# Second layer of a graph network: kept score blocks used as transposed probabilities instead of being transposed back

### Which function is being tuned?

```python
h = x @ edge_w
e = h @ h.T                                  # symmetric
e = jnp.where(adj > 0, e, NEG_BIG)           # adj is not symmetric
edge_att = jax.nn.softmax(e, axis=1)
combined_att = node_att * edge_att
support = x @ weight
output = adj * combined_att @ support
```

### Which lines change?

A row now masks, exponentiates and transposes only its own blocks. A block that a later row needs is kept with that row's transposed mask already added (a second mask load, from the transposed adjacency; VectorE does the addition). In the later row it is used as it lies, as transposed probabilities: VectorE takes the maximum over the kept blocks element by element, TensorE transposes the 128 x 128 result so that VectorE can finish the maximum, TensorE spreads the negated row maximum across partitions, VectorE adds it to the kept blocks, ScalarE applies the exponential and makes the high part, and GpSimd makes the low part. The sum of a row comes from two columns of ones beside `support`, and the high part is multiplied with the high and the low part of `support` in two products instead of one. The addition of the bias to x on GpSimd comes later. The additions in the diff's core are, in order, the programs of SyncE, GpSimd, ScalarE, VectorE and TensorE:

```diff
+            for i in range(NT):
+                if i + 1 < NT:
+                    if i + 1 < HALF:
+                        load_mask(i + 1, 1)
+                        load_mask_t(i + 1, 0)
+                    if i >= 1:
+                        sp.wait_ge(o_ready, i)
+                        sp.dma_start(out_v[i - 1], o_sb[:, (i - 1) % 2, :]).then_inc(out_stored[(i - 1) % 2], 16)
+                    load_mask_t(i + 1, 1)
+                    if i + 2 < NT:
+                        load_mask(i + 2, halves(i + 2)[0])
...
+            for i in range(1, NT):
+                for q in range((i + 3) // 4):
+                    j0, j1 = kept_chunk(i, q)
+                    pool.wait_ge(khi_ready, chunk_count(i, q))
+                    nc.gpsimd.tensor_tensor(pt_lo[:, j0:j1, :], kept_column(i, j0, j1),
+                                            pt_hi[:, j0:j1, :].bitcast(f32), ALU.subtract).then_inc(klo_ready, 1)
...
+            def kept_exp(i, q):
+                w = kept_column(i, *kept_chunk(i, q))
+                act.wait_ge(sub_ready, chunk_count(i, q))
+                nc.scalar.activation(w, w, ACT.Exp).then_inc(kexp_ready, 1)
+            def kept_hi(i, q):
+                j0, j1 = kept_chunk(i, q)
+                act.wait_ge(kexp_ready, chunk_count(i, q))
+                act.wait_ge(quarter_done, 4 * (i - 1) + q + 1)
+                nc.scalar.copy(pt_hi[:, j0:j1, :], kept_column(i, j0, j1)).then_inc(khi_ready, 1)
...
+                n = i + 1
+                quarters = list(own_quarters(i))
+                chunks = (n + 3) // 4 if n < NT else 0
+                if i > 0:
+                    kept_hi(i, (i + 3) // 4 - 1)
+                for q in quarters[:2]:
+                    transposed_hi(i, q)
+                if n < HALF:
+                    make_mask_t(n, 0)
+                    make_mask(n, 1)
+                    make_mask_t(n, 1)
+                for q in quarters[2:]:
+                    transposed_hi(i, q)
+                if i == 0:
+                    act.wait_ge(vneg_s, 1)
...
+                if n < NT:
+                    exp_own(n)
                 if i + 2 < NT:
-                    make_mask(i % 2, 16 * (i // 2 + 2))
-                if i + 1 < NT:
-                    exp_row(i + 1, (i + 1) % 2)
+                    make_mask(i + 2, halves(i + 2)[0])
+                for q in range(chunks):
+                    kept_exp(n, q)
+                    if q > 0:
+                        kept_hi(n, q - 1)
+                if n >= HALF - 1 and n + 1 < NT:
+                    make_mask_t(n + 1, 1)
...
+            def keep_half(i, h):
+                k0, k1 = kept_span(i, h)
+                if k0 < k1:
+                    dve.wait_ge(mask_t_ready, kept_count(i, h))
+                    w = (mask_t0, mask_t1)[h]
+                    if h == 1:
+                        last = nc.vector.tensor_tensor(
+                            kept[:, k0 - HALF:, i, :], strips[:, k0 * P:k1 * P].rearrange("p (t n) -> p t n", n=P),
+                            w[:, 0:k1 - k0, :], ALU.add)
+                    else:
+                        for k in range(k0, k1):
+                            last = nc.vector.tensor_tensor(kept_column(k, i, i + 1).squeeze(1),
+                                                           strips[:, k * P:(k + 1) * P], w[:, k - k0, :], ALU.add)
+                    last.then_inc(kept_ready, 1)
+            def column_maxima(i):
+                if 2 <= i < NT:
+                    dve.wait_ge(kept_ready, kept_count(i - 1, i // HALF))
+                    nc.vector.tensor_reduce(col_max[:, :], kept_column(i, 0, i).rearrange("p j n -> p n j"), AX.X,
+                                            ALU.max).then_inc(colmax_ready, 1)
...
+                m0, m1 = (0, 2) if i == 0 else (0, 3) if i < HALF else (1, 3)
+                if i > 0:
+                    dve.wait_ge(colt_done, i)
+                    nc.vector.tensor_reduce(row_max3[:, i % 2, 2:3], ps[:, row_bank(i), 0:P], AX.X, ALU.max
+                                            ).then_inc(cmr_ready, 1)
+                    dve.wait_ge(cmr_ready, i)
+                dve.wait_ge(em_ready, half_count(i, 1))
+                nc.vector.tensor_reduce(neg_max[:, i % 2:i % 2 + 1], row_max3[:, i % 2, m0:m1], AX.X, ALU.max,
+                                        negate=True).then_inc(nmax_ready, 1)
...
+            def kept_minus_max(i, q):
+                j0, j1 = kept_chunk(i, q)
+                w = kept_column(i, j0, j1)
+                dve.wait_ge(mbc_done, i)
+                nc.vector.tensor_tensor(w, w, ps[:, row_bank(i), 0:P].unsqueeze(1).broadcast_to([P, j1 - j0, P]),
+                                        ALU.add).then_inc(sub_ready, 1)
...
                                         node_att[:, i:i + 1], ALU.is_lt, ALU.mult).then_inc(rf_ready, 1)
+                dve.wait_ge(quarter_done, 4 * i + 4)
+                nc.vector.reciprocal(row_rsum[:, s:s + 1], ps[:, 6 + s, D:D + 1]).then_inc(rr_ready, 1)
...
+            for i in range(NT):
+                n = i + 1
+                quarters = list(own_quarters(i))
+                chunks = (n + 3) // 4 if n < NT else 0
+                if i > 0:
+                    if i == 1:
...
+                    finish_row(i - 1)
+                if n < HALF:
+                    masked_half(n, 0)
+                    keep_half(n, 0)
+                for q in quarters[:2]:
+                    transposed_lo(i, q)
+                if n < NT:
+                    masked_half(n, 1)
+                    row_maximum(n)
+                for q in quarters[2:]:
+                    transposed_lo(i, q)
+                if n < NT:
+                    keep_half(n, 1)
...
+                for q in range(chunks):
+                    kept_minus_max(n, q)
+                column_maxima(n + 1)
...
-                    for j in range(4 * c, min(4 * c + 4, i)):
-                        t = j - 4 * c
-                        last = nc.tensor.transpose(ps[:, c, t * P:(t + 1) * P], kept_strip(j, i, i + 1).squeeze(1),
-                                                   ident[:, :])
...
+                else:
+                    pe.wait_ge(colmax_ready, i - 1)
+                    found = col_max[:, :]
...
+                nc.tensor.transpose(ps[:, row_bank(i), 0:P], found, ident[:, :]).then_inc(colt_done, 1)
...
+                pe.wait_ge(nmax_ready, i + 1)
+                nc.tensor.transpose(ps[:, row_bank(i), 0:P], neg_max[:, i % 2:i % 2 + 1].broadcast_to([P, P]),
+                                    ident[:, :]).then_inc(mbc_done, 1)
...
+            def quarter_products(i, q):
...
+                if 4 * q < i:
+                    pe.wait_ge(klo_ready, chunk_count(i, q))
+                if 4 * q + 4 > i:
+                    pe.wait_ge(ptlo_ready, own_quarter_count(i, q))
+                for j in range(4 * q, 4 * q + 4):
+                    o = ps[:, 6 + i % 2, :]
+                    nc.tensor.matmul(o[:, 0:DX], pt_hi[:, j, :], s_hi[:, j, :], start=(j == 0), stop=False)
+                    nc.tensor.matmul(o[:, 0:D], pt_hi[:, j, :], s_lo[:, j, :], start=False, stop=False)
+                    last = nc.tensor.matmul(o[:, 0:DX], pt_lo[:, j, :], s_hi[:, j, :], start=False,
+                                            stop=(j == NT - 1))
+                last.then_inc(quarter_done, 1)
...
+                n = i + 1
+                quarters = list(own_quarters(i))
+                if n < HALF:
+                    score_half(n, 0)
+                    pe.wait_ge(p_ready, i + 1)
+                    for q in quarters[:2]:
+                        transpose_quarter(i, q)
+                    score_half(n, 1)
+                    for q in quarters[2:]:
+                        transpose_quarter(i, q)
+                else:
+                    if n < NT:
+                        score_half(n, 1)
+                    pe.wait_ge(p_ready, i + 1)
+                    for q in quarters:
+                        transpose_quarter(i, q)
+                    if n < NT:
+                        column_maximum(n)
+                for q in range(4):
+                    quarter_products(i, q)
+                    if n < NT and q == (1 if n < HALF else 0):
+                        spread_maximum(n)
```

More of the change, by code:

```diff
@@ L39, in build_two_graph_blocks @@
     HALF = NT // 2
-    KEPT_A = 56
+    NAT = 3
     SLOPE = 0.01
@@ L68, in build_two_graph_blocks @@
         minus_half = sb("minus_half", [P, NT])
-        w1_raw = sb("w1_raw", [P, KD, 2 * D + 2])
-        bgc_bc = sb("bgc_bc", [P, D])
         bias_bc = sb("bias_bc", [P, D])
-        gate_bias = sb("gate_bias", [P, 2])
         wait_cell = sb("wait_cell", [P, 1])
+        early = ExitStack()
         l0 = ExitStack()
-        with l0:
+        with early, l0:
+            z_sb = sb("z_sb", [P, ZR, GT, D], f32, early)
+            stage_hi = sb("stage_hi", [P, 2, KD, GN], f32r, early)
+            stage_lo = sb("stage_lo", [P, 2, KD, GN], f32r, early)
```

(231 more changed lines are left out.)

88 lines of the change are left out of this document (18 added, 70 removed).

### What does the profiler show before the change?

The page is one execution under the profiler, slowest core; times in us unless marked ns, Lnnn a source line. Parts: engine busy times, 40 slices in busy tenths (PEclk is TensorE's granted clock), DMA queues, the critical chain, the costliest instruction groups (busy, mean ns, idle before and its releaser), DMA issues.

```text
span 428.3 us, 7153 instructions
## 1 busy us (share of the span) xinstructions
PE 397.8 (93%) x2832; PEld 370.9 (87%) x2832; DVE 296.8 (69%) x583; ACT 261.7 (61%) x348; POOL 36.5 (9%) x49
## 2 busy tenths in 40 slices
PE   0199999999999999999996989999999999999996
PEld 0189999999999999999885878888888888889985
DVE  1478469998999699799699654545555555555663
ACT  0334478887878687684372665656665666666541
POOL 0231001001000004001037000000000000000000
PEclk9999999999999999999998999999999999999999
DMA  6836003544253333000031023322332222333000
GB/s 185 256 105 192 2 0 100 157 140 142 61 176 112 98 98 98 0 2 2 0 135 64 0 99 110 112 109 101 110 113 89 100 107 112 116 136 118 12 14 24
DMA packets 18362, 39.68 MB, mean 93 GB/s; under 512 B 2592, under 2 KB 7968, under 8 KB 16288
## 3 DMA queue, kind: packets, MB, share of 16 engines
q1 hardware_dynamic: 8800, 22.55, 14.9%
q0 software_dynamic: 8448, 16.78, 13.3%
q10 hardware_dynamic: 1088, 0.00, 0.1%
HBM read 37.23 MB, written 2.10 MB: 92 GB/s over the span
## 4 chain that ended last, share of the span: by engine, by line
PE 86%; DVE 6%; issue 5%; ACT 2%; POOL 0%; DVEq 0%; POOLq 0%; ACTq 0%
PE ps L226 19%; PE ps L969 14%; PE ps L867 7%; PE ps L868 7%; PE ps L973 7%; PE ps L882 7%; PE ps L884 7%; PE ps L883 7%; PE ps L956 7%; PE ps L940 3%; PE ps L825 2%; DVE em L520 1%; DVE stage_lo L527 1%; DVE z_sb L520 1%; DVE hh_lo L711 1%
## 5 line engine op out<-in xcount | busy, mean ns | idle before, releaser
L969 PE MATMUL ps<-s_hl,pt_hi 128*128 128x512 f32 x256 | 93.1, 402 | 0.0
L460 ACT CAST pt_hi<-ps 128x512 fp32r<-128x512 f32 x64 | 34.7, 589 | 65.4 <-PE ps L956 65.3
L882 PE MATMUL ps<-ab_hi,e_hi 128*128 128x258 f32 x256 | 72.4, 283 | 0.0
L883 PE MATMUL ps<-ab_lo,e_hi 128*128 128x256 f32 x256 | 72.1, 282 | 0.0
L884 PE MATMUL ps<-ab_hi,e_lo 128*128 128x258 f32 x256 | 72.1, 281 | 0.0
L973 PE MATMUL ps<-s_hl,pt_lo 128*128 128x256 f32 x256 | 69.3, 281 | 0.0
L867 PE MATMUL ps<-ab_hi,adj_ring 128*128 128x258 f32 x256 | 61.7, 282 | 0.0
L868 PE MATMUL ps<-ab_lo,adj_ring 128*128 128x258 f32 x256 | 61.7, 282 | 0.0
L969 PEld LDWEIGHTS ps<-s_hl,pt_hi 128*128 128x128 f32 x256 | 48.2, 188 | 10.3
L735 DVE CUSTOM_DVE_ANT_0 em<-ps,mask 128x1024 f32<-128x1024 f32 x32 | 39.0, 1219 | 20.8 <-issue 19.1
L973 PEld LDWEIGHTS ps<-s_hl,pt_lo 128*128 128x128 f32 x256 | 48.1, 188 | 0.7
(11 more groups left out here) (116 smaller groups left out, 728.9 us busy)
## 6 DMA issues: line engine op xcount, KB each, us to landing
adj_ring<-in_adj_t_dram POOLq DMA_DIRECT2D x16, 1024.0 KB, 5.5
mask<-in_adj_dram SPq DMA_DIRECT2D x16, 1024.0 KB, 4.8
x_sb<-in_x_dram SPq DMA_DIRECT2D x4, 512.0 KB, 9.5
out_dram<-o_sb SPq DMA_DIRECT2D x16, 128.0 KB, 1.7
w_raw<-in_L_gnn_W_sa_dram SPq DMA_DIRECT2D x1, 256.0 KB, 4.6
a_bc<-in_L_gnn_a_sa_dram SPq DMA_DIRECT2D x1, 256.0 KB, 6.6
w_raw<-in_L_gnn_W_gcnb_dram SPq DMA_DIRECT2D x1, 256.0 KB, 7.9
w_raw<-in_L_gnn_edge_w_dram SPq DMA_DIRECT2D x1, 256.0 KB, 5.1
```

Of the source, the lines that this page charges most:

```text
L882: nc.tensor.matmul(ps[:, t, 0:DX], hi, ab_hi[:, j, 0, 0:DX], start=(j == 0), stop=False)
L883: nc.tensor.matmul(ps[:, t, 0:D], hi, ab_lo[:, j, 0, 0:D], start=False, stop=False)
L969: return nc.tensor.matmul(ps[:, 6 + i % 2, :], pt_hi[:, j, :], s_hl[:, j, :, :], start=(j == 0), stop=(j == NT - 1))
```

### What were the times without the change?

| | |
|---|---|
| median of 3 | 428.45 us |
| profiled execution, its own time | 429.95 us |
| its span | 428.3 us |
| granted TensorE clock, mean | 0.996 of full |
| busy in the whole span: TensorE, VectorE, ScalarE, GpSimd | 93%, 69%, 61%, 9% |
| busy in 300 to 400 us (100 us of rows): TensorE, VectorE, ScalarE, GpSimd | 100.0, 58.6, 61.0, 0.0 us |
| eight-block transposes that open rows 1 to 6 | at 264.05, 276.60, 288.58, 300.34, 311.86, 323.38 us |
| the same for rows 13, 14 and 15 | at 399.76, 409.57, 418.09 us |
| GpSimd addition of 128 x 1024 | 2.40 us |
| issue of one DMA by SyncE | 0.33 us |
| VectorE, first to last small operation of a row's factor, then one 128 x 256 update | 412.34 to 412.87 us, 0.48 us |

### Did it help?

New time over old: 1.0817, so slower.

The kernel takes 463.05 us after the change (median of 4 executions, 462.07 to 464.65), beside 428.38 us before: a ratio of 1.0817, 95% interval 1.0785 to 1.0848. It is slower by 34.7 us, where 4.6 us were forecast and at most 14 allowed for.

A forecast was written before the change was run, and what follows sets the result against it. TensorE bounded the second layer before; afterwards an ordered loop over the transposed mask load was to bound rows 7 to 13. 428.4 + 13 - 5.5 + 1 = 437 us, taken as 433 for overlap, range 419 to 442.

The forecast's parts named there:

- the plain count of TensorE's work: Whole kernel: 26.1 us of transposes go, 3.3 for maxima and 2 for products come, giving 408 us.
- this loop: Rows 7 to 13: mask load after a finished row, ScalarE, VectorE's maximum, TensorE's wait; about 12.6 us a row.
- 413 us as the outcome if TensorE set the pace: Second layer, strongest other side: loop closes faster, rows at TensorE's pace, removed transposes show; about 413 us, faster 0.25.
- the size of the loop: Rows 7 to 13: about 12.6 us a row against about 10.7 now, so seven rows lose some 13 us.
- The landing of the load: Transposed mask load in the loop: lands in 2.4 us, between 1.7 for 128 KB and 4.8 for 1 MB.
- The three quarters of products behind the maximum: End of the loop on TensorE: spread of the maximum and the other three quarters of products, 4.6 us.
- everything else in the loop: Loop's other terms: finish 1.1, issue 0.7, mask 0.6, high parts 1.2, low parts 0.6, masking 0.8, maximum 0.6 us.
- terms might overlap: Final sum: several loop terms may overlap more than counted, so 437 us was lowered to 433.
- The early rows: Rows 0 to 6 save about 3 us by fewer transposes; first rows may lose 1 to later bias addition.
- The last rows: Row 14 saves about 1.5 us, the last row with its tail 1.

### Why was the prediction right about the direction and wrong about the size?

**The main cause.** The change made the load of each further transposed mask wait, in SyncE's program, behind the store of a finished row. ScalarE, working in order, waited for that mask before it made the next row's high parts; VectorE needed these before it took the following row's maximum; and TensorE needed that maximum after a quarter of its products. Rows 7 to 13 thus took 105.3 us instead of 72.8. With nothing but the load moved ahead of the store they took 69.6, and the kernel 421.2 us instead of 463.05.

**What was right.** The prediction named this loop, link by link, against the plain count of TensorE's work, by which fewer transposes would give 408 us. That count was sound as a count: with the load moved and the bias added earlier TensorE was busy for 377.4 us instead of 397.8, 20.4 less, and 20.8 were counted. The prediction also named 413 us as the outcome if TensorE set the pace, and that kernel took 412.5; this agreement is partly luck. In its profile rows 7 to 13 are only 3.1 us shorter than before the change, with TensorE idle for 7.7 of them, and rows 1 to 6 only 1.3. Row 0 ends 6.9 us earlier, through gains ahead of the rows that the prediction did not have, and the last two rows are 6.2 us shorter.

**The step that failed: the size of the loop.** It was put at 12.6 us a row, and measured 15.0 on the mean of seven rows; a row before the change took 10.4, not the 10.7 assumed. So the seven rows lost 32.5 us and not 13. Two terms were too small.
- The landing of the load was taken as 2.4 us, between a store of 128 KB (1.7) and a load of 1 MB (4.8). The seven loads of 448 down to 64 KB took 4.60, 3.79, 4.06, 3.73, 3.33, 2.67 and 1.99 us in the chain of waits, 3.45 on the mean. The next mask load was issued 0.5 us behind each of them on the same queue; whether that slowed them was not tried. The Trainium skill, "DMA: Bandwidth & Descriptors", section "Anatomy of one DMA — SWDGE (gpsimd) path", gives a fit of about 2.0 us plus bytes over 436 GB/s for another issuing path. By it the 64 KB load takes an estimated 2.15 us, near the 1.99 of the trace; the 320 KB load takes an estimated 2.8, where the trace has 4.06, and the measurement decides.
- The three quarters of products behind the maximum were counted at full clock, 4.3 us. Between the ends of rows 8 and 9 they took 6.7 (382.95 to 389.6), more than half of them 0.21 us apart instead of 0.12, at a granted clock of 0.50. TensorE had stood idle for 4.8 us just before. Over rows 7 to 13 its granted clock was 0.81 of full; with the load moved it was 1.00, and the same work kept it busy for 61.5 us instead of 74.2. Of the 35.7 us won there, 12.7 were busy time of TensorE, the clock's part, and 23.0 waiting.

In the row that took 16.0 us these two terms came to 4.1 and 6.8 us (with the spread of the maximum) against 2.4 and 4.6; everything else in the loop came to 5.2 against 5.6, shorter parts making up for a longer masking.

Having counted 437 us, the prediction then lowered it to 433, because terms might overlap; it gave no row for that, and the range ended at 442.

**The early rows.** They were to save 3 us and lose 1 to the later bias addition. Row 0 ended 0.6 us later and rows 1 to 6 lost 7.2. GpSimd stood idle for 7.2 us between its reduction and the first addition, and row 0 waited 7.5 us for that addition; with the additions between the reductions the kernel was 8.1 us faster. The loss in rows 1 to 6 is mostly the same loop at work earlier. Counted between the issues of the stores they took 71.8 us before the change and 79.0 after it, 72.2 with the load alone moved, 76.8 with the bias alone moved and 70.5 with both.

**Gains it did not see.** The late bias addition left VectorE alone while it normalised: four operations took 1.4 us instead of 6.3, and in the kernel before, that order alone made 5.8 us (some of which may be a shorter gap at the start). And the change ends GpSimd's program with an ordinary operation; in the kernel before, that alone was worth 3.7 us. They hid part of the loss: row 0 ended only 0.6 us late in spite of its wait of 7.5. The two were not tried together.

**The last rows.** Rows 14 and 15 were to win 2.5 us and won 5.7; they have few own blocks and no further transposed mask to wait for, which is read from the program; no run took it apart.

**Rivals.** Too much work on GpSimd is out as the cause: with its subtractions all but removed the kernel still took 459.1 us. Too much work on VectorE is out as well: with the load moved it had the same operations to do in rows 7 to 13, and they were 35.7 us shorter. What limits these rows once the loop is gone is open. TensorE is then busy for 61.5 of 69.6 us and VectorE for 60.4, with its maximum over kept blocks (2.3 to 3.7 us a row) as its largest piece; no run took that piece away.

### What carries over to other kernels?

When work moves to engines that run in order, follow one whole lap of their waits: which load is issued behind which store, who waits for it in front of other work, and where the bottleneck engine meets the result. A load whose buffer is free must not stand behind the wait of an unrelated store; here one such line cost 41.9 us and turned a gain into a loss. Where a wait leaves TensorE idle, the cost is the wait and the slower products behind it. And when work is moved out of a stretch, look also at what the engines left behind in it gain.

### What did the runs show of the hardware that was not expected?

- **GpSimd and VectorE.** GpSimd's additions of 128 x 1024 slowed VectorE's tensor-scalar operations (128 x 256 from SBUF, four in 6.26 us against 1.37), but its subtractions, beside the last 1.6 us of VectorE's reduction, hardly slowed that (2.69 us with them and 2.65 without; 2.79 with the load moved, where they overlapped for 1.7 us). The Trainium skill, "GPSIMD Engine Reference", section "8. Key points", says that the two share their SBUF interfaces, with contention for VectorE instructions in a two-port mode or with two SBUF inputs; the traces agree in so far as the reduction, with one SBUF input, was hardly slowed; which mode VectorE used in the tensor-scalar operations no trace here shows.
- **Switching GpSimd's kind of work.** Between a reduction across partitions and an ordinary operation, in either order, GpSimd stood idle for 6.1 to 7.5 us without a wait that the profile shows. At the start of an execution the gap was 13.3 and 10.6 us in two kernels that end with a reduction, and 0.3 us in all those profiled that end with an ordinary operation, the same kernel with one such operation added among them. This fits an engine that keeps, from one execution to the next, what it used last; the inside of it was not seen.
- **The maximum over kept blocks.** It takes 2.02 us for 1024 elements a partition and 3.59 for 1920, 1.8 ns for each further element, where VectorE's masked sum with maximum takes 1.22 us for 1024.
